# Second-layer attention operands permuted at their write to DRAM, the first split shared by two engines, and expert sends with waits

## The chip, the cores and the metric

The kernel runs on one core of a Trainium2 chip. The metric is device time in microseconds (us) of one execution; lower is better. SP is the engine that issues the plain transfers, GpSimd (POOL) issues the indirect ones.

## The reference

Two transformer layers on x of shape (4, 512, 128), float32, 16 heads of dimension 8. Each layer normalizes x and adds an attention and a feed-forward branch to it. The second layer's attention takes heads by a plain reshape, and its feed-forward is a top-2 mixture of 8 experts with a capacity. Cut to what matters:

```python
def layer0(x):
    xn = layernorm(x)
    q, k, v = split(xn @ qkv_w.T + qkv_b)            # heads of 8 columns
    attn = softmax(q @ k.T / sqrt(8)) @ v
    return x + attn @ proj_w.T + proj_b + (silu(xn @ wg.T) * (xn @ wu.T)) @ wd.T

def layer1(x):
    xn = layernorm(x)
    q = (xn @ Wq.T + bq).reshape(B, 16, S, 8)        # a head is 32 tokens x 128 columns
    ...                                              # k, v alike; scores masked by 64 x 64 blocks
    top_p, top_i = top_k(softmax(xn @ gate_w.T), 2)
    out = sum(comb[:, e] * expert_e(xn) for e in range(8))   # at most 320 tokens per choice and expert
    return x + attn_out + out
```

In the second layer head h is made of tokens 32h to 32h + 31; its 512 positions are (token t, column block c), 16 blocks to a token, and its 8 dimensions are the columns of a block. So a head's operand rows gather columns from 16 blocks and 32 tokens.

## The kernel before, in words

**Units.** The work is eight units, one for each layer and sequence: units 0 to 3 are the first layer, 4 to 7 the second (`B` = 4, `U` = 8). A unit has 16 slots. In each slot TensorE makes two pairs of score products for the unit (`score_mms`, L767), ScalarE their exponentials (L998), TensorE the value products (`value_mms`, L783), and for the next unit two pairs of products (`max_mms`, L752) whose row maxima VectorE reduces (L1158). The maxima run ahead: the first 24 pairs (`LEAD`) come before unit 0, so the maxima of unit u begin at slot 4 of unit u - 1. All of these share three pairs of PSUM banks, taken in turn by one fixed list (`taken`, `take_pair`).

**Operands.** Queries and keys come as float32 out of a projection (`qk_mm`, L713, copied to `qk_f` by ScalarE at L984) and are split into three bfloat16 parts: cast, subtract, cast, subtract (`parts`, L544 to L556; VectorE for unit 0, GpSimd for the later units). SP writes the parts into six slots of `z_dram` in DRAM, `[slot, 128, 512]`, three transfers a side (`operand_writes`, L404), and reads them back as rows of 48 partitions by head into `QO` and `KO`, which lie in two halves of the partitions with 8 heads each. For the first layer that is one transfer for each side and half (`operand_reads_0`, L418; `first_reads` for unit 0). For the second layer a row is put together from 16 runs of 32 elements (64 bytes), one transfer for each head and side: 16 for each half (`operand_reads_1`, L439 to L449), and behind each half one transfer of mask rows for the first three such units (L454). Rows 56 to 58 of `QO` are the negative row maxima, split in three by GpSimd (`split_max`), transposed, copied by ScalarE (`maxima_copy`, L991) and put into place by SP (`max_rows`, L456 to L460), four heads of each half at a time.

**SP's order** is written out by hand. In unit u, with p = u + 2 and n = u + 1 (`sync_unit`, L463): maxima rows of unit u, second half; the writes of p; the reads of p (for the second layer only the first half); maxima rows of n, first half; then the second half of the reads of p. In unit 6 it first loads the expert tokens (`load_places`, L372) and their metadata. TensorE waits for the first half of the maxima rows at the start of a unit (`tensor_unit`, L936), for the second half at slot 8, and for all rows of a unit's operands and mask at its first maxima pair (`max_mms`, L742 to L744).

**Experts.** Tokens are scattered to their expert's places by indirect transfers of GpSimd (`scatter`, L528), the experts run inside units 6 and 7, and results go back by five indirect transfers for each expert (`send_results`, L532 to L540). For experts 0 to 2 each of the five waits for one more exponential. When all are sent, SP loads the results (`load_results`, L395), they are added, and the output is stored. ScalarE's copy of expert e's results waits for the sends of e - 2 (`result_copy`, L1031).

**Start.** VectorE first makes constant rows (`rows_setup`, L1292 to L1297), then the statistics of x, and after the first projections the two sides' parts for unit 0, one after the other.

Of the kernel before, what the change touches and what calls it, by code (L numbers as in the profile page):

```python
# [6 lines left out]
BF16 = mybir.dt.bfloat16  # L7
# [10 lines left out]
def build(nc, x, wq, wk, wv, bq, bk, bv, wo, bo, wg_T, wu_T, wd_T, src_blocks, tgt_blocks, router_T, eg_T, eu_T,  # L18
# [27 lines left out]
    z_dram = [[nc.dram_tensor(f"z{i}_{side}", (6, P, S), BF16, kind="Internal").ap() for side in range(2)]  # L46
              for i in range(2)]
    x_places = nc.dram_tensor("x_places", (N_PLACES + 2 * T, ROW), F32, kind="Internal").ap()

    y_tokens = nc.dram_tensor("y_tokens", (2 * T + N_PLACES, D), F32, kind="Internal").ap()  # L50

    with ExitStack() as ctx:
# [198 lines left out]

        Z_WRITES, M_DMAS = 3, 2

# [22 lines left out]
        def reads_of(u):  # L276

            return 16 * sum(4 if layer(v) == 0 else 32 for v in range(u % 3, u + 1, 3))

# [124 lines left out]
        def operand_writes(sp, p, side):  # L404
            if p >= 2 and side == 0:
                sp.wait_ge(qk_rows[(p - 2) % 3], reads_of(p - 2))
                if p == 2:
                    for landed in first_rows:
                        sp.wait_ge(landed, 16 * 4)
            for i in range(3):  # L410
                sp.wait_ge(part_ready[side], 3 * p + i + 1)
                a, z, step = SLOTS[i][side]
                dst = z_dram[p % 2][side].rearrange("s m t -> m s t")[:, a:z:step, :]
                n = len(range(a, z, step))
                sp.dma_start(dst, part[i][:, side, :].unsqueeze(1).to_broadcast([P, n, S])).then_inc(
                    z_written[side], 16)

        def operand_reads_0(sp, p):  # L418
            if p >= 3:
                sp.wait_ge(exp_done, 32 * (p - 2))  # L420
            for half in range(2):
                for side, t in ((0, QO), (1, KO)):
                    if half == 0:
                        sp.wait_ge(z_written[side], 16 * Z_WRITES * (p + 1))
                    src = z_dram[p % 2][side].rearrange("s (d h) t -> (s d) h t", h=H)
                    sp.dma_start(t[p % 3][64 * half:64 * half + PROD_ROWS],
                                 src[:, 8 * half:8 * half + 8, :]).then_inc(qk_rows[p % 3], 16)

        def first_reads(sp):

            for side, a, n, landed in ((0, 0, 2, first_rows[0]), (0, 2, 2, first_rows[1]), (1, 0, 2, first_rows[0]),
                                       (1, 2, 2, first_rows[1]), (0, 4, 4, qk_rows[0]), (1, 4, 4, qk_rows[0])):
                sp.wait_ge(z_written[side], 16 * Z_WRITES)
                src = z_dram[0][side].rearrange("s (d h) t -> (s d) h t", h=H)
                for half in range(2):
                    sp.dma_start((QO, KO)[side][0][64 * half:64 * half + PROD_ROWS, a:a + n],
                                 src[:, 8 * half + a:8 * half + a + n, :]).then_inc(landed, 16)

        def operand_reads_1(sp, p, half):  # L439

            if half == 0:
                for side in range(2):
                    sp.wait_ge(z_written[side], 16 * Z_WRITES * (p + 1))
                sp.wait_ge(exp_done, 32 * (p - 2))
            for j in range(8):
                for side, t in ((0, QO), (1, KO)):
                    rows = t[p % 3][64 * half:64 * half + PROD_ROWS, j, :]
                    src = z_dram[p % 2][side].rearrange("s (d c) (h t) -> h (s d) c t", c=H, t=32)[8 * half + j]
                    sp.dma_start(rows.rearrange("p (c t) -> p c t", c=H), src).then_inc(qk_rows[p % 3], 16)  # L449
            if p < B + 3:  # L450
                sp.wait_ge(mask_ready, 1)
                dst = QO[p % 3][64 * half + MASK_ROW:64 * half + MASK_ROW + NB]
                src = mask_q[:].rearrange("p c b t -> p (c b t)").unsqueeze(1).to_broadcast([NB, 8, S])
                sp.dma_start(dst, src).then_inc(mask_rows, 16)  # L454

# [7 lines left out]
        def sync_unit(sp, u):  # L463
# [8 lines left out]
            if p < U:  # L472
                operand_writes(sp, p, 0)
                operand_writes(sp, p, 1)
                if u < 2:
                    for dst, src in expert_loads[0:2] if u == 0 else expert_loads[2:3]:
                        sp.dma_start(dst, src).then_inc(experts_loaded, 16)
                if layer(p) == 0:
                    operand_reads_0(sp, p)
                else:  # L480
                    operand_reads_1(sp, p, 0)
            if u == U - 2:
# [4 lines left out]
            if u == U - 2:  # L487
                load_places(sp, 7)
            if p < U and layer(p) == 1:
                operand_reads_1(sp, p, 1)  # L490
            if u < 2:
# [40 lines left out]
        def send_results(pool, e):  # L532
# [3 lines left out]
            for j in range(JE):  # L536
                if e < 3:

                    pool.wait_ge(exp_done, 2 * result_slot(e) + 2 + j)
                pool.indirect_dma_start(out=y_tokens[:], out_offset=bass.IndirectOffsetOnAxis(  # L540
                    ap=meta[:].bitcast(I32)[:, e, j, 0:1], axis=0), in_=y_sb[e % 2][:, j, :],
                    in_offset=None).then_inc(y_sent[e % 2], 16)

        def parts(eng, p, side):  # L544
# [3 lines left out]
            if p >= 1:  # L548
                eng.wait_ge(z_written[side], 16 * Z_WRITES * p)
            eng.tensor_copy(part[0][:, side, :], f).then_inc(part_ready[side], 1)  # L550
# [4 lines left out]
            eng.wait_ge(part_ready[side], base + 2)  # L555
            eng.tensor_tensor(part[2][:, side, :], f, part[1][:, side, :], ALU.subtract).then_inc(part_ready[side], 1)  # L556

        def split_max(pool, u, a):
# [170 lines left out]
        def value_bias(pe):  # L729

            pe.wait_ge(proj_loaded, 16 * 3)
            pe.matmul(ps[:, PV_BANK, 0:D], b_v0[:].to_broadcast([P, P]), w_proj[0][:], start=True, stop=True).then_inc(
                v_bias_ps, 1)
# [242 lines left out]
        def xnT_copy(act, p, bank):  # L976
            act.wait_ge(xnT_ps, p + 1)
            act.copy(xnT[p % 4][:], ps[:, bank, :]).then_inc(xnT_ready, 1)

        def qk_copy(act, p, side, bank):  # L980
            act.wait_ge(qk_ps, 2 * p + side + 1)
            if p >= 1:
                act.wait_ge(part_ready[side], 3 * p)
            act.activation(qk_f[:, side, :], ps[:, bank, :], ACT.Identity,  # L984
# [410 lines left out]
        def _(sp):  # L1395
# [14 lines left out]
            operand_writes(sp, 1, 1)  # L1410
            operand_reads_0(sp, 1)
            max_rows(sp, 0, 0)
# [38 lines left out]
        def _(dve):  # L1451
            rows_setup(dve)
            statistics(dve, 0)
# [3 lines left out]
            statistics(dve, 1)  # L1457
            parts(dve, 0, 0)
            parts(dve, 0, 1)
            read_v(dve, 0, 5)  # L1460
# [9 lines left out]
        def _(act):  # L1470
            act.wait_ge(zeros, 1)
            act.activation(warm[:], eps_t[:], ACT.Exp).then_inc(warmed, 1)
            xnT_copy(act, 0, SIDE)
            qk_copy(act, 0, 0, PV_BANK)
            qk_copy(act, 0, 1, 4)
            xnT_copy(act, 1, SIDE)
            qk_copy(act, 1, 0, SIDE)
# [7 lines left out]
        def _(pe):  # L1485
# [10 lines left out]
            value_bias(pe)  # L1496
            pe.wait_ge(v_read, 1)
            for q in range(20):
                max_mms(pe, q)
# [60 lines left out]
```

## Time and profile before

| | us |
|---|---|
| median of 3 runs | 526.23 |
| lowest, highest | 525.78, 526.65 |
| the profiled execution | 523.88 |
| its span | 521.8 |
| granted TensorE clock, mean share | 0.953 |

| engine | busy us | share of the span |
|---|---|---|
| PE (TensorE) | 455.7 | 87% |
| DVE (VectorE) | 400.0 | 77% |
| ACT (ScalarE) | 330.0 | 63% |
| POOL (GpSimd) | 267.7 | 51% |

The span runs from the first to the last instruction of the profiled execution; the execution's own time is a little longer. Times in rows are counted from the span's start. A timeline row gives start, duration, engine, line, operation, output and inputs, and in brackets how long the engine was idle before it and what ended that. "SPq" and "PEld" are SP's transfer issues and TensorE's weight loads.

### The profile page before, as it was taken

Reading aid. Unit: us, or ns where it says so; the run is one execution under the profiler, and the core shown is the slowest. Engines: PE = TensorE matmul, PEld = TensorE weight load, DVE = VectorE, ACT = ScalarE, POOL = GpSimd, SP = SyncE. Lnnn points to the kernel's source line nnn. Section 1 sums busy time; section 2 is a strip of 40 time slices with the busy share of each in tenths; the row PEclk is TensorE's granted clock in tenths of the full one; section 3 lists DMA queues with packets and bytes.
Section 4 is the critical chain, followed back from the end, with each engine's and each line's share of the span. In section 5 each row is a group of like instructions: output and inputs, shape, how many; then the busy total and the mean of one; then the engine's idle time right before and its main releaser. Section 6 shows DMA issues by size and latency. Waiting matters only on the chain.

```text
span 521.8 us, 9469 instructions
## 1 busy us (share of the span) xinstructions
PE 455.7 (87%) x3442; PEld 177.4 (34%) x3442; DVE 400.0 (77%) x558; ACT 330.0 (63%) x435; POOL 267.7 (51%) x503
## 2 busy tenths in 40 slices
PE   3555989999999999999999988987899999999963
PEld 1201223324432443243324222221245453555512
DVE  4699789986999699969995988798886777723304
ACT  2201677775777677857775777777766567577561
POOL 6781085723535473786478658874202233163344
PEclk9855899999999999999999999999999999999995
DMA  3796439434820361645262626264721111010026
GB/s 86 232 234 103 76 118 271 153 137 155 170 96 10 124 64 14 67 134 70 23 68 84 122 30 68 98 116 65 101 55 36 41 54 50 2 52 16 31 79 192
DMA packets 140734, 48.27 MB, mean 93 GB/s; under 512 B 109954, under 2 KB 135058, under 8 KB 139858
## 3 DMA queue, kind: packets, MB, share of 16 engines
q1 hardware_dynamic: 138386, 42.93, 39.0%
q0 software_dynamic: 2304, 4.76, 2.7%
q8 instruction: 27, 0.44, 0.3%
q14 instruction: 17, 0.14, 0.1%
HBM read 22.81 MB, written 23.14 MB: 88 GB/s over the span
## 4 chain that ended last, share of the span: by engine, by line
PE 54%; DVE 19%; ACT 10%; issue 9%; SPq 5%; DMA 2%; POOL 0%; ACTq 0%; POOLq 0%; DVEq 0%
PE ps L783 14%; DVE mx L1158 12%; PE ps L767 9%; PE ps L752 7%; ACT PT L998 6%; SPq L449 4%; PE ps L832 4%; PE ps L824 3%; PE ps L713 2%; PE ps L825 2%; PE ps L807 2%; PE ps L847 2%; PE ps L844 2%; PE ps L808 2%; PE ps L791 1%
## 5 line engine op out<-in xcount | busy, mean ns | idle before, releaser
L1158 DVE TENSOR_REDUCE mx<-ps 128x2 f32<-128x1024 f32 x256 | 307.7, 1222 | 58.3 <-PE ps L752 54.7
L998 ACT ACTIVATE PT<-ps 128x1024 f32<-128x1024 f32 x256 | 258.8, 1025 | 108.3 <-PE ps L767 102.4
L783 PE MATMUL ps<-PT,Vp 128*32 128x512 f32 x1024 | 138.1, 612 | 4.5 <-ACT PT L998 4.4
L752 PE MATMUL ps<-KO,QO 48*128 48x512 bf16 (+1 forms) x512 | 103.9, 404 | 33.5 <-ACT PT L998 15.7
L767 PE MATMUL ps<-QO,KO 59*128 59x512 bf16 x512 | 100.0, 389 | 1.5 <-DVE mx L1158 1.1
L540 POOL DMA_INDIRECT y_tokens<-expert_io,meta x40 | 38.6, 964 | 67.4 <-ACT expert_io L1033 52.4
L767 PEld LDWEIGHTS ps<-QO,KO 59*128 59x128 bf16 x512 | 24.5, 93 | 137.6 <-issue 75.2
L1180 DVE SCALAR_TENSOR_TENSOR th<-th,ps 128x320 f32<-128x320 f32 (+1 forms) x56 | 25.5, 456 | 31.9 <-ACT th L1018 31.6
L752 PEld LDWEIGHTS ps<-KO,QO 48*128 48x128 bf16 (+1 forms) x512 | 25.6, 96 | 63.1 <-ACT PT L998 29.7
L528 POOL DMA_INDIRECT x_places<-xe,place_i x32 | 31.9, 996 | 20.4 <-ACT PT L998 14.6
L565 POOL CAST mp<-mx 128x32 bf16<-128x32 f32 x16 | 3.4, 212 | 72.8 <-DVE mx L1158 68.9
L783 PEld LDWEIGHTS ps<-PT,Vp 128*32 128x32 f32 x1024 | 20.3, 108 | 45.7 <-issue 39.5
L1018 ACT ACTIVATE th<-ps 128x320 f32<-128x320 f32 (+1 forms) x56 | 23.1, 418 | 11.9 <-PE ps L824 6.5
L1196 DVE SCALAR_TENSOR_TENSOR h_all<-th,ps 128x320 f32<-128x320 f32 (+1 forms) x56 | 25.7, 459 | 1.9
L824 PE MATMUL ps<-expert_io,eg 128*128 128x320 f32 x64 | 24.4, 463 | 1.5 <-DVE h_all L1196 0.6
L991 ACT COPY mT<-ps 24x512 bf16<-24x512 bf16 x16 | 8.9, 559 | 24.9 <-PE ps L759 24.9
L511 POOL TENSOR_SCALAR xe<-xs,mv,rstd 128x128 f32<-128x128 f32 x28 | 22.2, 802 | 2.3 <-DMA x_places<-xe,place_i 1.7
L1033 ACT ACTIVATE expert_io<-ps,meta 128x128 f32<-128x128 f32 x40 | 11.2, 372 | 18.0 <-PE ps L832 18.0
L825 PE MATMUL ps<-expert_io,eu 128*128 128x320 f32 x64 | 22.4, 432 | 0.0
L832 PE MATMUL ps<-ed,h_all 128*128 128x128 f32 x160 | 19.4, 276 | 1.2 <-DVE h_all L1196 1.2
L832 PEld LDWEIGHTS ps<-ed,h_all 128*128 128x128 f32 x160 | 18.9, 192 | 3.0 <-DVE h_all L1196 1.7
L1164 DVE RECIPROCAL rden<-ps 128x32 f32<-128x32 f32 x16 | 5.6, 349 | 17.2 <-PE ps L791 17.2
(167 smaller groups left out, 494.6 us busy)
## 6 DMA issues: line engine op xcount, KB each, us to landing
z<-part SPq DMA_DIRECT2D x16, 384.0 KB, 2.6
z<-part SPq DMA_DIRECT2D x16, 256.0 KB, 3.0
QO<-z SPq DMA_DIRECT2D x64, 48.0 KB, 2.7
KO<-z SPq DMA_DIRECT2D x64, 48.0 KB, 2.9
x_places<-expert_io SPq DMA_DIRECT2D x2, 1300.0 KB, 7.3
expert_io<-x_places SPq DMA_DIRECT2D x8, 320.0 KB, 3.5
QO<-z SPq DMA_DIRECT2D x6, 384.0 KB, 11.9
KO<-z SPq DMA_DIRECT2D x6, 384.0 KB, 12.5
```

The costliest lines, as they stand in the source:

```text
L528: pool.indirect_dma_start(out=x_places[:], out_offset=bass.IndirectOffsetOnAxis(ap=place_i[:, b, t, k:k + 1], axis=0), in_=xe[p % 2][:, t, ...
L540: pool.indirect_dma_start(out=y_tokens[:], out_offset=bass.IndirectOffsetOnAxis(ap=meta[:].bitcast(I32)[:, e, j, 0:1], axis=0), in_=y_sb[e ...
L752: mm = pe.matmul(ps[:, 2 * pair + half, :], rows_of(QO[u % 3], half, 2 * s + jj, rows, (qt, qt + 1)), rows_of(KO[u % 3], half, 2 * s + jj, ...
L767: mm = pe.matmul(ps[:, 2 * pair + half, :], rows_of(KO[u % 3], half, 2 * s + jj, ROWS, (k, k + 1)), rows_of(QO[u % 3], half, 2 * s + jj, R ...
L783: last = pe.matmul(ps[32 * g:32 * g + 32, PV_BANK, :], Vp[u % 2][:, k, head(s, g), :], PT[:, (2 * t + g % 2) % 4, g // 2, :], start=(s % 2 ...
L824: pe.matmul(ps[:, 2 * pair, 0:HALF], eg[:, e, cols], x_T, start=True, stop=True).then_inc(gate_ps[1], 1)
L825: pe.matmul(ps[:, 2 * pair + 1, 0:HALF], eu[:, e, cols], x_T, start=True, stop=True).then_inc(up_ps[1], 1)
L832: last = pe.matmul(across(pair, j * P, (j + 1) * P), h1_T[:, e % 2, i, j * P:(j + 1) * P], ed[:, e, i, :], start=(i == 0), stop=(i == EB - 1))
L998: act.activation(PT[:, e % 4], ps[:, 2 * pair:2 * pair + 2, :], ACT.Exp).then_inc(exp_done, 1)
L1158: dve.tensor_reduce(mx[:, a, qt, col:col + 5:4], ps[:, 2 * pair:2 * pair + 2, :], AX_X, ALU.max, negate=True).then_inc(max_read, 1)
L1180: dve.scalar_tensor_tensor(out=t, in0=t, scalar=1.0, in1=gate, op0=ALU.add, op1=ALU.mult).then_inc(gate_done[L], 1)
L1196: dve.scalar_tensor_tensor(out=dst, in0=t, scalar=0.5, in1=up, op0=ALU.mult, op1=ALU.mult).then_inc(h_ready[L], 1)
```

## The change

It has three parts.

1. For second-layer units the parts are written to a second tensor, `z_heads`, of shape (16 heads, 6 slots, 128, 32): one transfer for each slot, 6 a side, each of 128 partitions x 16 runs of 64 bytes. A head's row is then 16 x 32 elements, 1 KB, in one piece, and the operands are read by four transfers a unit, like the first layer's, all ahead of the maxima rows of the next unit, the two mask transfers too.
2. In the start, ScalarE makes the first cast of each side from PSUM and the second casts from `qk_f`; VectorE keeps the subtractions. The constant rows are made after the second statistics. TensorE waits for ScalarE's first casts before it writes those PSUM banks again.
3. The waits between the sends of an expert's results go from experts 0 to 2 to experts 0 to 6; expert 6's five sends wait for 0, 0, 1, 1 and 2 further exponentials.

```diff
+    z_heads = [[nc.dram_tensor(f"z_heads{i}_{side}", (H, 6, P, 32), BF16, kind="Internal").ap() for side in range(2)]
+               for i in range(2)]
...
         def reads_of(u):
-            return 16 * sum(4 if layer(v) == 0 else 32 for v in range(u % 3, u + 1, 3))
+            return 16 * 4 * len(range(u % 3, u + 1, 3))
+
+        def writes_of(p):
+            return 16 * sum(3 if layer(v) == 0 else 6 for v in range(p + 1))
...
                 sp.wait_ge(part_ready[side], 3 * p + i + 1)
                 a, z, step = SLOTS[i][side]
+                if layer(p) == 1:
+                    for slot in range(a, z, step):
+                        dst = z_heads[p % 2][side].rearrange("h s m t -> s m h t")[slot]
+                        sp.dma_start(dst, part[i][:, side, :].rearrange("p (h t) -> p h t", h=H)).then_inc(
+                            z_written[side], 16)
+                    continue
...
-        def operand_reads_0(sp, p):
+        def operand_reads(sp, p):
...
+                    if layer(p) == 0:
+                        src = z_dram[p % 2][side].rearrange("s (d h) t -> (s d) h t", h=H)
+                    else:
+                        src = z_heads[p % 2][side].rearrange("h s (d c) t -> (s d) h (c t)", c=H)
                     sp.dma_start(t[p % 3][64 * half:64 * half + PROD_ROWS],
                                  src[:, 8 * half:8 * half + 8, :]).then_inc(qk_rows[p % 3], 16)
+            if B <= p < B + 3:
+                sp.wait_ge(mask_ready, 1)
+                for half in range(2):
+                    dst = QO[p % 3][64 * half + MASK_ROW:64 * half + MASK_ROW + NB]
+                    src = mask_q[:].rearrange("p c b t -> p (c b t)").unsqueeze(1).to_broadcast([NB, 8, S])
+                    sp.dma_start(dst, src).then_inc(mask_rows, 16)
...
-        def operand_reads_1(sp, p, half):
...
-            for j in range(8):
-                for side, t in ((0, QO), (1, KO)):
-                    rows = t[p % 3][64 * half:64 * half + PROD_ROWS, j, :]
-                    src = z_dram[p % 2][side].rearrange("s (d c) (h t) -> h (s d) c t", c=H, t=32)[8 * half + j]
-                    sp.dma_start(rows.rearrange("p (c t) -> p c t", c=H), src).then_inc(qk_rows[p % 3], 16)
...
-                if layer(p) == 0:
-                    operand_reads_0(sp, p)
-                else:
-                    operand_reads_1(sp, p, 0)
+                operand_reads(sp, p)
...
-            if p < U and layer(p) == 1:
-                operand_reads_1(sp, p, 1)
...
-                if e < 3:
+                if e < E - 1:
-                    pool.wait_ge(exp_done, 2 * result_slot(e) + 2 + j)
+                    pool.wait_ge(exp_done, 2 * result_slot(e) + 2 + (j if e < E - 2 else j // 2))
...
+        def first_rest(dve, side):
+            f = qk_f[:, side, :]
+            dve.wait_ge(qk_f_ready, side + 1)
+            dve.wait_ge(part_ready[side], 1)
+            dve.tensor_tensor(f, f, part[0][:, side, :], ALU.subtract).then_inc(rest_ready[side], 1)
+
+        def third_part(dve, side):
+            dve.wait_ge(part_ready[side], 2)
+            dve.tensor_tensor(part[2][:, side, :], qk_f[:, side, :], part[1][:, side, :], ALU.subtract).then_inc(
+                part_ready[side], 1)
...
+        def first_casts(act, side):
+            bank = (PV_BANK, 4)[side]
+            act.activation(part[0][:, side, :], ps[:, bank, :], ACT.Identity, bias=(b_q, b_k)[side][0][:]).then_inc(
+                part_ready[side], 1)
+
+        def second_casts(act, side):
+            act.wait_ge(rest_ready[side], 1)
+            act.copy(part[1][:, side, :], qk_f[:, side, :]).then_inc(part_ready[side], 1)
...
         def _(dve):
-            rows_setup(dve)
             statistics(dve, 0)
...
             statistics(dve, 1)
-            parts(dve, 0, 0)
-            parts(dve, 0, 1)
+            rows_setup(dve)
+            for side in range(2):
+                first_rest(dve, side)
+            for side in range(2):
+                third_part(dve, side)
...
             qk_copy(act, 0, 0, PV_BANK)
+            first_casts(act, 0)
             qk_copy(act, 0, 1, 4)
+            first_casts(act, 1)
+            for side in range(2):
+                second_casts(act, side)
...
             pe.wait_ge(proj_loaded, 16 * 3)
+            pe.wait_ge(part_ready[0], 1)
...
             pe.wait_ge(v_read, 1)
+            pe.wait_ge(part_ready[1], 1)
             for q in range(20):
```

## Rows read from the trace of the kernel before

**Rows 1.** The page: the span, and the chain that ended last, by line.

```profile
span 521.8 us, 9469 instructions
...
PE ps L783 14%; DVE mx L1158 12%; PE ps L767 9%; PE ps L752 7%; ACT PT L998 6%; SPq L449 4%; PE ps L832 4%; PE ps L824 3%; PE ps L713 2%; PE ps L825 2%; PE ps L807 2%; PE ps L847 2%; PE ps L844 2%; PE ps L808 2%; PE ps L791 1%
```

**Rows 2.** Waits, 190 to 380 us: total us, times, longest us.

```profile
PE ps L752 <- DMA QO<-mask_q: 2.1, 2, 1.4
...
PEld ps L767 <- DMA QO<-mT: 0.8, 2, 0.5
PEld ps L814 <- DMA expert_io<-x_places: 0.5, 1, 0.5
```

**Rows 3.** Timeline of ScalarE: output copies, o_T copies and K copies, units 2 to 5.

```profile
211.42 0.58 ACT L1004 COPY o_sb<-ps 128x512 f32<-128x512 f32 x1
221.33 0.58 ACT L1042 COPY o_T<-ps 128x512 f32<-128x512 f32 x1
224.72 0.68 ACT L984 ACTIVATE qk_f<-ps,b_k 128x512 f32<-128x512 f32 x1
...
265.04 0.58 ACT L1004 COPY o_sb<-ps 128x512 f32<-128x512 f32 x1
...
279.03 0.68 ACT L984 ACTIVATE qk_f<-ps,b_k 128x512 f32<-128x512 f32 x1
...
316.41 0.58 ACT L1004 COPY o_sb<-ps 128x512 f32<-128x512 f32 x1
...
326.33 1.01 ACT L1045 COPY o_T<-ps 128x512 f32<-128x512 f32 x1
330.99 0.68 ACT L984 ACTIVATE qk_f<-ps,b_k 128x512 f32<-128x512 f32 x1
```

**Rows 4.** Timeline of SP, units 3 to 5: operand writes, maxima rows, one fetch's end.

```profile
229.37 4.90 SPq L415 DMA_DIRECT2D z<-part  x6
...
257.82 1.53 SPq L460 DMA_DIRECT2D QO<-mT  x2
...
270.63 0.64 SPq L449 DMA_DIRECT2D KO<-z  x1
271.31 0.79 SPq L454 DMA_DIRECT2D QO<-mask_q  x1
...
284.04 3.84 SPq L415 DMA_DIRECT2D z<-part  x6
...
309.75 1.53 SPq L460 DMA_DIRECT2D QO<-mT  x2
...
335.64 4.01 SPq L415 DMA_DIRECT2D z<-part  x6
...
358.24 1.54 SPq L460 DMA_DIRECT2D QO<-mT  x2
```

**Rows 5.** Busy times by window, during a fetch: engines, clock, DMA share, GB/s.

```profile
237.00:251.00 14.00, 13.79 (x214) 6.01 (x212) 13.83 (x34) 9.98 (x13) 10.76 (x29) 1.00 0.63 65
```

**Rows 6.** DMA issues: operation, count, KB each, median us to landing.

```profile
z<-part SPq DMA_DIRECT2D x16, 384.0 KB, 2.6
...
QO<-z SPq DMA_DIRECT2D x64, 48.0 KB, 2.7
...
xs<-in_x SPq DMA_DIRECT2D x4, 256.0 KB, 3.2
```

**Rows 7.** Timeline of the start: SP and VectorE.

```profile
0.79 0.44 SPq L1280 DMA_DIRECT2D xs<-in_x  x1
...
2.43 1.91 DVE L1297 CAST key_rows<-ident 8x512 bf16<-8x512 f32 x1 [0.71 <-POOL ident_bf L1289]
...
14.79 0.69 DVE L556 TENSOR_TENSOR part<-qk_f,part 128x512 bf16<-128x512 f32 x1
...
18.24 1.85 SPq L436 DMA_DIRECT2D QO<-z  x4
```

**Rows 8.** Timeline of GpSimd: the first send of the last expert.

```profile
498.24 0.96 POOL L540 DMA_INDIRECT y_tokens<-expert_io,meta  x1 [2.12 <-ACT expert_io L1033]
```

More of the change, by code:

```diff
@@ L250, in build @@
         SLOTS_U = 16
-        Z_WRITES, M_DMAS = 3, 2
+        M_DMAS = 2
         PAIRS_U, LEAD = 32, 24
@@ L423, in operand_reads_0 @@
                     if half == 0:
-                        sp.wait_ge(z_written[side], 16 * Z_WRITES * (p + 1))
-                    src = z_dram[p % 2][side].rearrange("s (d h) t -> (s d) h t", h=H)
+                        sp.wait_ge(z_written[side], writes_of(p))
+                    if layer(p) == 0:
+                        src = z_dram[p % 2][side].rearrange("s (d h) t -> (s d) h t", h=H)
+                    else:
+                        src = z_heads[p % 2][side].rearrange("h s (d c) t -> (s d) h (c t)", c=H)
                     sp.dma_start(t[p % 3][64 * half:64 * half + PROD_ROWS],
                                  src[:, 8 * half:8 * half + 8, :]).then_inc(qk_rows[p % 3], 16)
+            if B <= p < B + 3:
[4 more added lines that the diff above has]
+                    sp.dma_start(dst, src).then_inc(mask_rows, 16)
         def first_reads(sp):
@@ L432, in first_reads @@
                                        (1, 2, 2, first_rows[1]), (0, 4, 4, qk_rows[0]), (1, 4, 4, qk_rows[0])):
-                sp.wait_ge(z_written[side], 16 * Z_WRITES)
+                sp.wait_ge(z_written[side], writes_of(0))
                 src = z_dram[0][side].rearrange("s (d h) t -> (s d) h t", h=H)
@@ L437, in first_reads @@
                                  src[:, 8 * half + a:8 * half + a + n, :]).then_inc(landed, 16)
-        def operand_reads_1(sp, p, half):
[L441 to L444, printed above, removed]
-            for j in range(8):
-                for side, t in ((0, QO), (1, KO)):
-                    rows = t[p % 3][64 * half:64 * half + PROD_ROWS, j, :]
-                    src = z_dram[p % 2][side].rearrange("s (d c) (h t) -> h (s d) c t", c=H, t=32)[8 * half + j]
-                    sp.dma_start(rows.rearrange("p (c t) -> p c t", c=H), src).then_inc(qk_rows[p % 3], 16)
[L450 to L454, printed above, removed]
         def max_rows(sp, u, a):
@@ L548, in parts @@
             if p >= 1:
-                eng.wait_ge(z_written[side], 16 * Z_WRITES * p)
+                eng.wait_ge(z_written[side], writes_of(p - 1))
             eng.tensor_copy(part[0][:, side, :], f).then_inc(part_ready[side], 1)
@@ L1410, in _ @@
             operand_writes(sp, 1, 1)
-            operand_reads_0(sp, 1)
+            operand_reads(sp, 1)
             max_rows(sp, 0, 0)
```

## The prediction

> **What bounds the kernel now.** I read the page first, then the waits, then the stages around the change. The profiled execution took 523.88 us, of which 521.8 us is the span [rows 1]. The chain by line has TensorE's matmuls in front, then VectorE's maxima (L1158) and ScalarE's exponentials (L998); no engine alone sets the pace, they hand PSUM banks to each other. One entry is no arithmetic: SP's issues at L449 hold 4.3% of the chain [rows 1]. L449 is the loop that fetches the second layer's operands. An entry in the chain says only that the work was late somewhere, not by how much, so I asked for waits. Between 190 and 380 us TensorE stood 2.1 us before the maxima's matmuls (L752) for the last transfers of that fetch, in two waits; 0.5 us for the first expert's tokens, which SP fetches behind it; and 0.8 us for the rows of maxima [rows 2]. These are small beside 522 us: a long fetch ends only just late.
>
> What the waits are worth is read from the distance between two ScalarE copies. From the output copy that ends a unit to the K copy of the next unit: 13.30 us in unit 3 (224.72 - 211.42), 13.99 in unit 4 (279.03 - 265.04), 14.58 in unit 5 (330.99 - 316.41). In unit 5 the o_T copy between them takes 1.01 instead of 0.58 us, which is 0.43 of its excess [rows 3]. So the late fetch cost 0.69 in unit 4 and 0.85 in unit 5.
>
> **The change, part by part. The fetch.** Now a second-layer unit has 6 writes and 32 reads of 48 KB by SP, in two groups of 16, the second one behind the maxima's rows; a group's last read starts at 270.63, its mask rows at 271.31 [rows 4], and the matmuls need them three to four slots into the unit. After the change 12 writes and 4 reads are issued, and everything stands ahead of the maxima's rows of the next unit. The pieces of 64 B don't vanish: 32 x 768 reads become 12 writes of 128 partitions x 16 heads = 2,048 pieces, 24,576 either way. They move from reading to writing, from the end of the chain to its start.
>
> What goes: 0.69 + 0.85 us, and in unit 6 the wait for the expert's tokens, 0.5 us, since SP has then been free for some time. I take 2.0 us. Upper bound: all waits of the three rows, 3.4 us; lower bound: nothing, if another wait stands just behind.
>
> What the writes cost: no row shows a write of 64 B. The nearest row is the same pieces read: from 237 to 251 us sixteen reads of 768 pieces (12,288) kept the 16 DMA engines busy for 0.63 of 14 us, 0.63 x 14 x 16 / 12,288 = 11.5 ns each, with whatever else ran counted in [rows 5]. I take 11.5 ns, because source and destination change places and the piece stays the same. A write of 2,048 is 128 per engine, 1.47 us. The upper row is the pace at which the reads really went: 0.68 us from one issue to the next for 48 per engine [rows 4], 14.2 ns, or 1.81 us a write.
>
> Then the clock of unit 5, the tightest. Its writes start at 335.64 [rows 4]; the twelfth is issued 11 x 1.47 = 16.2 us later and lands after 2.6 us, as the writes of 384 KB do [rows 6], and 0.4 more for its longer stay: 354.8. Three reads that wait for it, 1.85 / 4 = 0.46 us each [rows 7], end at 356.2. Behind them SP issues the maxima's rows, which are ready at 358.24 [rows 4]: 2.0 us to spare. In unit 4, with two mask issues of 0.79 more, it is 284.04 + 16.2 + 3.0 + 1.4 + 1.6 = 306.2 against 309.75; in unit 3, 251.6 against 257.82; unit 2 has no less. So I put nothing here, but the cover is thin: TensorE already waits for those rows at two unit starts [rows 2], so each us that SP comes late is a us of time. The other queue that counts is the DMA queue itself: in unit 5 the last reads may still move when the maxima's rows enter it; 0 to 1 us, I take nothing.
>
> **The first parts.** VectorE loses its row set-up ahead of the first statistics; the cast ends at 4.34 (2.43 + 1.91) [rows 7], while the x load, SP's first, issued at 0.79 [rows 7], should be there after 3.2 us [rows 6], so 0.3 us comes forward. The set-up then runs while VectorE would wait for the first projections. But the split changes hands four times between ScalarE and VectorE, and ScalarE does both sides' first casts before a second one. Q's third part was ready at 14.79 + 0.69 = 15.48 [rows 7]. Now K's copy and K's first cast, two ScalarE passes of 0.68 us from PSUM [rows 3], come ahead of Q's second cast, 0.58 from SBUF where VectorE's pass was shorter: 15.48 - 0.3 + 1.36 = 16.5 at most, 16.3 as I take it. The reads of Q, started at 18.24 [rows 7], need Q's last write to land: 16.3 + 2 to 2.7 = 18.3 to 19.0. K's reads stand behind Q's four, so whatever K's parts gain buys nothing. What starts later here moves the whole span. I take +0.2 us, bounds -0.3 to +0.8. The new waits of TensorE (value bias, first maxima) are for ScalarE's first casts, which are over before the parts are, and the first maxima need the reads that follow all parts.
>
> **The sends.** Experts 3 to 6 are sent with waits on the exponentials. The last expert's sends, which the tail follows, stay as they are: they start when its results are copied, at 498.24, and GpSimd had been idle for 2.12 us before [rows 8]. Expert 6's wait reaches two exponentials past its own slot at most. Cost and gain zero; if that idle time is gone, each us is one of the tail.
>
> **The sum:** -2.0 + 0.2 = -1.8 us, from 523.9 to 522.1 in the profiled execution. That execution lies 2.35 us below the median of the runs, 526.23, and I carry the same difference over: 524.4 us.
>
> **Rivals. Writes of 64 B are dear** (slower). The place is SP's queue in units 2 to 5: reads that wait for the writes hold the maxima's rows back, and a unit cannot start without them. The spare 2.0 us of unit 5 is gone at 11.5 + 2.0 / (11 x 0.128) = 12.9 ns, and the gain at about 13.5. At 14.2 ns: unit 5's rows go out at 335.64 + 19.9 + 3.4 + 1.4 = 360.3, 2.1 late, unit 4's 0.6 late, with 1 to 2 us in each for reads still ahead in the queue; about 5.7 in all, 530.1 us. At twice 11.5 ns, 23 ns, the lateness is 15.6, 14.1 and twice 11.4 us with some 1.5 each, 58 us, near 582. For it: no write of that size is in the trace, and the spare is thin. Against it: reads of the size ran at 11.5 ns, and large writes land as fast as reads do (2.6 and 2.7 us) [rows 6]. The Trainium skill, "DMA: Bandwidth & Descriptors", Specifications, says that below 512 B a transfer does read-modify-write; no run here shows it for a write, and by that rule the 582 case is the one to expect.
>
> **The fetch was hidden well enough** (no change): the 1.5 us of units 4 and 5 go, but the next wait stands close behind (the o_T copy and the projections of the same slot), or the start loses up to 0.8 us. Then 526.2 less at most 1.0. For it: the waits are below 1.4 us each, and the chain is closely woven. Against it: unit 3, which is the same work without the wait, shows the shorter distance [rows 3].
>
> **How the numbers follow.** The forecast (gain of 1 to 4 us) gets 0.50, no change 0.22, dear writes 0.28, of which 0.18 near 14 ns and 0.10 far above. 0.2%, about 1.05 us, is what a measurement of this kernel can tell from no change. The range begins at 522.0 (3.4 of waits, 0.3 of start, and a little) and reaches to 530.5, past the 14.2 ns case; the far case is left out. The forecast's own range is 522.0 to 525.2.
>
> **What would show it.** Right: twelve writes per second-layer unit, SP some 1.5 us a write, four reads done ahead of the maxima's rows, no wait of L752 for mask rows or K, and units 4 and 5 at 13.3 and 13.7 us between the two copies. At the start: Q's reads within 0.8 us of 18.24, the first maxima later or earlier by the same. The tail unchanged, only earlier. Wrong: a wait of L767 for the maxima's rows that grew at the starts of units 3 to 6, writes at 1.8 us or more, or a first maximum a us later.

## The result and the profile after

The changed kernel takes 540.04 us in the median (538.14 to 542.05), against 524.69 for the kernel before in the same runs: a ratio of 1.0285, 95% interval 1.0264 to 1.0305. It is slower, and slower than the range that was forecast. The profiled execution has a span of 540.3 us where before it was 521.8 [rows 1]. It took 542.47 us, 2.4 above the median, so the 18.5 us of loss that the traces show are more than the 15.4 between the medians.

The page of the profile after; its sections are the span, the chain by line, one group of instructions, and issues with KB and us to landing:

```profile
span 540.3 us, 9388 instructions
...
PE ps L796 13%; DVE mx L1182 10%; PE ps L780 9%; PE ps L765 6%; DMA QO<-mT 5%; ACT PT L1022 4%; PE ps L837 3%; SPq L423 3%; PE ps L725 3%; PE ps L845 3%; PE ps L838 2%; PE ps L820 2%; PE ps L860 2%; PE ps L821 1%; PE ps L857 1%
...
L780 PE MATMUL ps<-QO,KO 59*128 59x512 bf16 x512 | 101.4, 394 | 14.5 <-DMA QO<-mT 13.2
...
QO<-z_heads SPq DMA_DIRECT2D x8, 384.0 KB, 7.2
KO<-z_heads SPq DMA_DIRECT2D x8, 384.0 KB, 7.5
```

SP's issues of the fetch have left the chain, as they should: 4% at L449 before [rows 1], none now, though the writes (L423) hold 3%. A new entry has come in: `DMA QO<-mT`, the maxima's rows on their way. L780 is the score product of a unit, L767 before. TensorE stood 13.2 us before it for those rows. The waits between 190 and 400 us say how often (total, times, longest; compare [rows 2]):

```profile
PEld ps L780 <- DMA QO<-mT: 15.0, 4, 7.4
PE ps L780 <- DMA QO<-mT: 13.2, 4, 6.9
...
POOL xe L511 <- DMA x_places<-xe,place_i: 5.5, 2, 2.9
...
PE ps L772 <- POOL mp L583: 1.8, 1, 1.8
```

Four waits, one at the start of each of the units 3 to 6: 0.85, 1.07, 4.30 and 6.95 us. Here is SP in units 4 and 5 (compare [rows 4]), and TensorE at the two long waits:

```profile
285.67 18.16 SPq L423 DMA_DIRECT2D z_heads<-part  x12
303.93 2.56 SPq L442 DMA_DIRECT2D QO<-z_heads  x1
308.48 0.32 SPq L442 DMA_DIRECT2D KO<-z_heads  x1
308.85 0.47 SPq L442 DMA_DIRECT2D QO<-z_heads  x1
309.36 0.47 SPq L442 DMA_DIRECT2D KO<-z_heads  x1
309.88 1.52 SPq L449 DMA_DIRECT2D QO<-mask_q  x2
313.05 30.08 SPq L465 DMA_DIRECT2D QO<-mT  x4
343.24 19.18 SPq L423 DMA_DIRECT2D z_heads<-part  x12
362.51 1.25 SPq L442 DMA_DIRECT2D QO<-z_heads  x1
366.01 0.32 SPq L442 DMA_DIRECT2D KO<-z_heads  x1
366.38 0.47 SPq L442 DMA_DIRECT2D QO<-z_heads  x1
366.89 0.47 SPq L442 DMA_DIRECT2D KO<-z_heads  x1
367.40 1.47 SPq L465 DMA_DIRECT2D QO<-mT  x2
```

```profile
320.39 0.61 PE L780 MATMUL ps<-QO,KO 59*128 59x512 bf16 x2 [4.30 <-DMA QO<-mT]
...
377.23 0.61 PE L780 MATMUL ps<-QO,KO 59*128 59x512 bf16 x2 [6.95 <-DMA QO<-mT]
```

SP issues the rows nearly when they are ready: in unit 4 at 313.05, right after ScalarE's copy of them (312.47, 0.56 us long), in unit 5 at 367.40, 0.6 after it. But an issue is not an arrival. The four reads of unit 5 land, by the semaphores of the trace (counters that a transfer raises as its data arrive), at 369.21, 371.75, 374.53 and 377.15, some 2.6 us apart; the rows behind them arrive at 377.2. A read that takes SP 0.47 us to issue keeps the DMA queue five times as long.

The loss by stages, from the starts of ScalarE's exponentials (us; a unit runs from its first exponential to the next unit's; "rows first" and "early scatters, old start" are experiments below):

| kernel | first exponential | unit 0 | 2 | 3 | 4 | 5 | 6 |
|---|---|---|---|---|---|---|---|
| before | 50.7 | 51.7 | 53.3 | 53.6 | 51.0 | 48.8 | 73.8 |
| after | 50.8 | 52.3 | 54.2 | 54.8 | 55.7 | 56.8 | 76.3 |
| rows first | 50.4 | 52.0 | 53.3 | 53.6 | 51.7 | 48.5 | 75.5 |
| early scatters, old start | 50.7 | 51.4 | 53.3 | 53.6 | 50.1 | 48.3 | 73.8 |

Units 1 and 7 agree within 0.1 us; the tail behind unit 7 is 0.5 us longer than before. The waits make 13.2 of 18.5. Two further costs follow from the same jam. The first is the clock. In windows (bounds, length, busy time and count of PE, PEld, DVE, ACT, POOL, then granted clock, DMA share, GB/s) around the two long waits:

```profile
310.00:320.00 10.00, 4.60 (x36) 1.08 (x36) 5.21 (x5) 4.56 (x6) 5.57 (x13) 0.89 0.90 130
320.00:324.00 4.00, 3.61 (x16) 0.47 (x16) 1.23 (x1) 1.15 (x2) 3.20 (x11) 0.50 0.00 0
366.00:376.00 10.00, 3.59 (x28) 0.58 (x21) 4.86 (x4) 3.79 (x5) 1.91 (x2) 0.82 1.12 160
376.00:380.00 4.00, 2.77 (x12) 0.33 (x12) 1.23 (x1) 1.02 (x1) 0.82 (x1) 0.50 0.04 9
380.00:386.00 6.00, 5.73 (x28) 1.46 (x24) 3.16 (x3) 3.45 (x4) 1.09 (x2) 0.50 0.08 25
```

After TensorE stood 4.30 and 6.95 us, its granted clock is 0.50 (1.2 of 2.4 GHz), and the first slots of the next unit pay: unit 5's first slot 4.9 us instead of 3.5, unit 6's first two 8.8 instead of 6.1. That is about 4 us. The second cost is GpSimd's scatter of tokens. While the writes run it lands late, GpSimd waits 2.87 us for it before it can fill the tile `xe` again, and so it splits the maxima later and TensorE waits for the split:

```profile
298.86 3.15 POOL L511 TENSOR_SCALAR xe<-xs,mv,rstd 128x128 f32<-128x128 f32 x4 [2.87 <-DMA x_places<-xe,place_i]
...
310.40 0.25 POOL L583 TENSOR_TENSOR mp<-mr,mp 128x32 bf16<-128x32 f32 x1
```

GpSimd waited 0.21 us at this place before. It costs unit 4's slot 13 1.45 us. What was forecast as gain did come: the two ScalarE copies of [rows 3] are 13.31 us apart in unit 4 (267.79 and 281.10), 13.87 in unit 5 (324.79 and 338.66), forecast 13.3 and 13.7, and no wait for mask rows is left.

### The profile page after: what moved, and what is told of

Same layout as the page of the kernel before. It is cut to its first block, busy times and chain, and to the rows that moved or that the text cites. A ratio compares the mean times of both kernels' runs of the same rounds, so it can differ in the third digit from the quotient of the medians.

```text
span 540.3 us, 9388 instructions
## 1 busy us (share of the span) xinstructions
PE 459.9 (85%) x3442; PEld 176.6 (33%) x3442; DVE 396.7 (73%) x554; ACT 332.2 (61%) x439; POOL 266.6 (49%) x503
## 4 chain that ended last, share of the span: by engine, by line
PE 51%; DVE 15%; DMA 10%; ACT 8%; issue 7%; SPq 5%; POOL 3%; ACTq 0%; POOLq 0%; DVEq 0%
PE ps L796 13%; DVE mx L1182 10%; PE ps L780 9%; PE ps L765 6%; DMA QO<-mT 5%; ACT PT L1022 4%; PE ps L837 3%; SPq L423 3%; PE ps L725 3%; PE ps L845 3%; PE ps L838 2%; PE ps L820 2%; PE ps L860 2%; PE ps L821 1%; PE ps L857 1%
## 5 line engine op out<-in xcount | busy, mean ns | idle before, releaser
L796 PE MATMUL ps<-PT,Vp 128*32 128x512 f32 x1024 | 140.4, 619 | 5.1 <-ACT PT L1022 4.4
L765 PE MATMUL ps<-KO,QO 48*128 48x512 bf16 (+1 forms) x512 | 105.6, 410 | 30.2 <-ACT PT L1022 14.0
L780 PE MATMUL ps<-QO,KO 59*128 59x512 bf16 x512 | 101.4, 394 | 14.5 <-DMA QO<-mT 13.2
L780 PEld LDWEIGHTS ps<-QO,KO 59*128 59x128 bf16 x512 | 24.6, 93 | 155.1 <-issue 73.7
L577 POOL CAST mp<-mx 128x32 bf16<-128x32 f32 x16 | 3.4, 211 | 75.5 <-DVE mx L1182 71.6
```

Source lines behind the costliest of these rows:

```text
L765: mm = pe.matmul(ps[:, 2 * pair + half, :], rows_of(QO[u % 3], half, 2 * s + jj, rows, (qt, qt + 1)), rows_of(KO[u % 3], half, 2 * s + jj, ...
L780: mm = pe.matmul(ps[:, 2 * pair + half, :], rows_of(KO[u % 3], half, 2 * s + jj, ROWS, (k, k + 1)), rows_of(QO[u % 3], half, 2 * s + jj, R ...
L796: last = pe.matmul(ps[32 * g:32 * g + 32, PV_BANK, :], Vp[u % 2][:, k, head(s, g), :], PT[:, (2 * t + g % 2) % 4, g // 2, :], start=(s % 2 ...
```

## The experiments

Ratios are to the kernel before on the same chip, with 95% intervals. Theory A is that the maxima's rows queue behind long reads, theory B that the 64-byte writes cost the time (the rival on record).

**Rows first.**

```diff
+                if layer(p) == 1:
+                    max_rows(sp, n, 0)
                 operand_reads(sp, p)
...
-            if n < U:
+            if n < U and (p >= U or layer(p) == 0):
```

> Theory A (the maxima's rows of the next unit stand behind four reads that take 2.3 to 2.7 us each in the DMA queue): with the rows ahead of the reads, TensorE's waits for them at the starts of units 3 to 6 (13.2 us together) are gone, the fall of the granted clock to 0.50 behind the two long ones too, and the reads, now in SP's queue behind the wait for the rows, still land before the slot that needs them. About 16 us less than the changed kernel, so between 522.5 and 525.5 us, at or just under the kernel before. Theory B (the writes of 64 B cost the time): the writes stay as they are, so at least 10 us of the 15 stay, 535 or more.

Measured: 527.26 us, 1.0074 (1.0055 to 1.0092). The same waits view:

```profile
POOL xe L513 <- DMA x_places<-xe,place_i: 6.3, 2, 3.3
...
PEld ps L829 <- DMA expert_io<-x_places: 2.6, 2, 1.7
...
PE ps L774 <- POOL mp L585: 2.0, 1, 2.0
...
PEld ps L782 <- DMA QO<-mT: 0.8, 2, 0.5
```

The waits for the rows are those of before again [rows 2], and the fall of the clock is gone with them. Theory A holds, and B falls: the writes are the same. But 3.6 us are left of which I expected 1.8 at most: the scatter still comes late (slot 13 of unit 4 is 4.4 us instead of 2.8), and in unit 6 the first expert's load, L829, makes slot 4 6.0 us instead of 4.3. The jam had more victims than the rows.

**The old fetch, with the new start and sends.** The writes go back to `z_dram` too; the cut shows the reads.

```diff
-                operand_reads(sp, p)
+                if layer(p) == 0:
+                    operand_reads_0(sp, p)
+                else:
+                    operand_reads_1(sp, p, 0)
...
+            if p < U and layer(p) == 1:
+                operand_reads_1(sp, p, 1)
```

> Only the start and the sends are changed. Both theories put the whole loss down to the fetch: within 0.5 us of the kernel before (the first exponential of the changed kernel came 0.1 us later, its tail was as long). Rival: the slower second slot of unit 0 (4.8 against 4.05 us) belongs to the start and is not made up later: 0.5 to 0.9 us slower than before.

Measured: 524.62 us, 1.0025 (1.0011 to 1.0039), 0.9 us more than the median before: outside the half microsecond expected. That is the rival's amount, but not in the rival's place: the second slot of unit 0 was 3.7 us in the profiled execution. The start and the sends were then tried one by one (below).

**Reads of 32 rows instead of 48.**

```diff
-                    sp.dma_start(t[p % 3][64 * half:64 * half + PROD_ROWS],
-                                 src[:, 8 * half:8 * half + 8, :]).then_inc(qk_rows[p % 3], 16)
+                    rows = PROD_ROWS if layer(p) == 0 else 32
+                    sp.dma_start(t[p % 3][64 * half:64 * half + rows],
+                                 src[0:rows, 8 * half:8 * half + 8, :]).then_inc(qk_rows[p % 3], 16)
```

> The second layer's reads fetch 32 of the 48 rows of each half; the rows of the last two slots are left as they were (left out of the computation: two of the six products). If the time of a read goes by its bytes, each lands 1.6 to 1.7 us after the one before it instead of 2.3 to 2.7. If it goes by the memory ports of the partitions it writes to (48 partitions of one half put 8 on some ports and 4 on others, 32 put 4 on each): 1.2 to 1.3 us. Theory A then: four reads are 3.2 to 4.5 us shorter, so the rows of units 3 and 4 come in time, those of unit 5 nearly, those of unit 6 2 to 4 us late instead of 7: 526 to 531 us. Theory B: the writes are the same, 537 or more.

Measured: 527.55 us, 1.0077 (1.0055 to 1.0098), one wait of 1.6 us for the rows left. Landings in unit 2 at 200.17, 201.40, 202.59: 1.2 us a read. Two thirds of the bytes take half the time. So the length of the reads is the lever; why 48 rows take so long is taken up again below.

**Reads by halves**, as before: the first half ahead of the rows, the second behind.

```diff
-                operand_reads(sp, p)
+                operand_reads(sp, p, (0, 1) if layer(p) == 0 else (0,))
...
+            if p < U and layer(p) == 1:
+                operand_reads(sp, p, (1,))
```

> The reads by halves as before: first half ahead of the maxima's rows, second half and its mask rows behind. Theory A: the queue ahead of the rows is about 5 us shorter. The waits at units 3 and 4 (1 us) go, that of unit 5 (4.3) goes, that of unit 6 (7.0) shrinks to 1 to 3: 525 to 529 us, and above the kernel with the rows first by 1 to 4. Theory B: 537 or more.

Measured: 526.43 us, 1.0051 (1.0033 to 1.0070). Inside the range, but not above the kernel with the rows first (the two intervals overlap). In the profiled executions the reads start earlier, so the last scatter is clear of them sooner (the first expert's load goes out at 371.28 instead of 374.13), unit 6's slot 4 stays at 4.3 us, and that outweighs the 1.0 us lost at unit 5's end.

**Plain writes, 1 KB in one piece**, which leaves out the permutation; everything else as changed.

```diff
-                        dst = z_heads[p % 2][side].rearrange("h s m t -> s m h t")[slot]
-                        sp.dma_start(dst, part[i][:, side, :].rearrange("p (h t) -> p h t", h=H)).then_inc(
-                            z_written[side], 16)
+                        dst = z_heads[p % 2][side].rearrange("h s m t -> (h s m t)").rearrange(
+                            "(s m c) -> s m c", s=6, m=P)[slot]
+                        sp.dma_start(dst, part[i][:, side, :]).then_inc(z_written[side], 16)
```

> The changed kernel with its twelve writes kept, but each as 128 rows of 1 KB in one piece instead of 2,048 pieces of 64 B (this leaves out the permutation: the second layer's operands are in a wrong order). The reads, their order in SP's list and their size are the same. Theory A (four reads of 2.5 us each in front of the maxima's rows): in units 2 to 4 the writes were over in time anyway, but now they end some 12 us sooner in each unit, so the reads are over before the rows are ready, and the waits for the rows go: 523 to 527 us. So the writes' length matters too, through the time at which the reads start. Theory B (the 64-B writes as such are what costs): the same 523 to 527. Theory C (the reads disturb wherever they stand): still over 530. This run tells C from A and B, and by its unit 4 whether the scatter of the tokens (2.9 us late behind the writes) comes in time once the writes are short: its slot 13 back from 4.2 to 2.8 us.

Measured: 531.4 us, 1.0152 (1.0120 to 1.0184). This missed my expectation and taught most. The waits:

```profile
POOL xe L511 <- DMA x_places<-xe,place_i: 13.0, 2, 6.5
...
PE ps L772 <- POOL mp L583: 4.0, 2, 2.9
...
PEld ps L780 <- DMA QO<-mT: 0.3, 1, 0.3
```

The reads are over when the rows come: in unit 5 K's first read goes out 9.1 us after the first write, not 22.8. But now GpSimd's scatter is on its way while they run, and GpSimd waits 6.5 us for it, twice. Theory C holds in that form: the ten microseconds of reads delay whoever comes next.

**Plain writes and the rows first**, the two diffs together.

> The same plain writes (permutation left out), with the maxima's rows ahead of the reads. Against the kernel with the rows first alone (1.0074 of before) this takes away only the length of the writes. If the scatter that waits behind the writes costs what unit 4's slot 13 shows (4.4 instead of 2.8 us), 1.5 us less: 525 to 526, with slot 13 at 2.8; unit 6's slot 4 (6.0 instead of 4.3), which I put down to the last scatter behind the four reads, stays long.

Measured: 524.95 us, 1.0029 (1.0012 to 1.0046); slot 13 at 2.8, unit 6's slot 4 at 5.9 us. Both slots are as expected: the length of the writes costs the scatter of unit 4, the reads cost the first expert's load.

**Early scatters**, on top of the rows first.

```diff
-                pool.wait_ge(exp_done, 2 * (SLOTS_U * u + slot + i) + 1)
+                pool.wait_ge(exp_done, 2 * (SLOTS_U * u + slot + i // step) + 1)
...
-                    scatter(pool, n, (3,), u, 7)
+                    scatter(pool, n, (3,), u, 6, 2)
...
-                scatter(pool, p, (1, 2, 3), u, 12)
+                scatter(pool, p, (1, 2, 3), u, 12, 2)
```

> The rows first, and the last scatters issued earlier: the fourth tile's pair without its own exponentials, the last unit's six at two for each slot, so that the last one is issued some 8 us earlier, ahead of the four reads in the queue. If unit 6's slot 4 is long because the first expert's load waits for a scatter that stands behind the reads, it goes from 6.0 to 4.3 us; unit 4's slot 13 loses perhaps 1 of its 1.6 us. 2 to 3 us less than the kernel with the rows first: 0.998 to 1.003 of before. If that slot stays at 6, the wait has another cause.

Measured: 523.2 us, 0.9992 (0.9980 to 1.0004). Both slots are back, 4.3 and 2.8 us. SP's list shows why the first:

```profile
359.56 0.35 SPq L442 DMA_DIRECT2D QO<-z_heads  x1
...
361.01 0.47 SPq L442 DMA_DIRECT2D KO<-z_heads  x1
367.58 1.62 SPq L379 DMA_DIRECT2D expert_io<-x_places  x2
```

With the rows first alone, that load went out at 374.13, when the last scatter had landed (374.11). A scatter issued there at 358.43, before the reads, landed 2.3 us later; the next one, issued at 361.25 among them, 10.8 us later.

**Early scatters with the old start and sends**; against the run before it:

```diff
-                if e < E - 1:
+                if e < 3:
...
-            rows_setup(dve)
-            for side in range(2):
-                first_rest(dve, side)
-            for side in range(2):
-                third_part(dve, side)
+            parts(dve, 0, 0)
+            parts(dve, 0, 1)
...
-            first_casts(act, 0)
```

> As the run with the early scatters, with the start and the sends of the kernel before. If start and sends cost the 1.3 us that the run without the new fetch measured (1.0025), 0.5 to 1.5 us less than the run with the early scatters, at 0.995 to 1.001 of before; if that was the state of TensorE's clock in unit 0 or a stall in unit 5 that any change of the program moves, the same as that run.

Measured: 522.38 us, 0.9980 (0.9966 to 0.9994): the new fetch, without the other two parts and with its neighbours moved, beats both kernels. In the profiled execution it gains 0.9 us in unit 4 and 0.5 in unit 5, where the fetch had been late; the kernel before with the early scatters alone was not run. The interval overlaps that of the run before it, so the start and the sends are not shown to cost anything here.

**The start alone, and the sends alone.** The first is the kernel with the old fetch with `if e < 3` put back as above, the second the kernel before with this edit:

```diff
-                if e < 3:
+                if e < E - 1:
...
-                    pool.wait_ge(exp_done, 2 * result_slot(e) + 2 + j)
+                    pool.wait_ge(exp_done, 2 * result_slot(e) + 2 + (j if e < E - 2 else j // 2))
```

> The kernel before with the changed start alone. The changed start's first exponential came at 50.0 to 50.8 us in eight profiles against 50.7, but the second slot of unit 0 took 4.6 to 5.0 us in five of them against 4.05. If the start is what cost the 1.3 us of start and sends together: 1.001 to 1.004. If not: within 0.1% of before.

> The kernel before with the changed sends alone. By my prediction no effect: within 0.1% of before. If they are what cost the 1.3 us: 1.001 to 1.004, and a wait for the last results at the end of unit 7 shows it.

Measured: 1.0001 (0.9990 to 1.0013) and 0.9997 (0.9986 to 1.0008). Neither costs or gains what can be measured. The 0.25% of the two together has no cause that these runs show; it stays open.

**Why a read of 48 rows takes 2.5 us.** Each read was cut into 32 and 16 rows:

```diff
+                    for r, n in ((0, PROD_ROWS),) if layer(p) == 0 else ((0, 32), (32, 16)):
+                        sp.dma_start(t[p % 3][64 * half + r:64 * half + r + n],
+                                     src[r:r + n, 8 * half:8 * half + 8, :]).then_inc(qk_rows[p % 3], 16)
```

> The changed kernel, each of the four reads of a second-layer unit as two transfers, the first 32 rows and the last 16. Alone, 32 rows landed 1.2 us apart (256 KB), 48 rows 2.3 to 2.7 (384 KB). Ports theory: the 16 rows go to half as many memory ports as the 32, with as many bytes on each of those, so the 128 KB take as long as the 256 KB, 1.2 us, and the pair 2.4. Bytes theory: the 16 rows take half of the 32 rows' 1.2 us, 0.6, and the pair 1.8. The time of the kernel is told by the sum of the reads: near 540 by the first, 532 to 536 by the second.

Measured: 538.24 us in a single run, so next to no saving, as by the ports theory. The pairs took 2.1 to 2.8 us between landings, 2.4 in the mean, which the ports asked too, but the parts 1.3 to 1.8 and 0.7 to 1.4 us, not 1.2 each. Next, the halves in turn, on the kernel with early scatters and the old start:

```diff
-            for half in range(2):
-                for side, t in ((0, QO), (1, KO)):
+            for side, t in ((0, QO), (1, KO)):
+                for half in range(2):
```

> The kernel with early scatters and the start and sends of before (0.998), its four reads in another order: the two halves of the partitions in turn instead of two transfers to the same half one after the other. Ports theory: neighbours in the queue write to different ports, so they overlap in part, and four reads take 7 to 9 us instead of 10; the kernel stays at 0.996 to 0.998, since little waits for these reads any more. Bytes theory: no change in the reads, 2.3 to 2.7 us each.

Measured: 522.94 us, 0.9975 (0.9963 to 0.9987), also faster than both. The reads did not overlap: in unit 2 they land at 210.76, 213.31, 215.87 and 218.26, 2.5 us apart. The Trainium skill, "SBUF — State Buffer", section "Can I just issue two DMAs to hit both halves?", says that two transfers to the two halves serialize; these landings agree.

Last, reads of other heights, by a row count for each read in the place of `PROD_ROWS`:

```diff
+                    rows = PROD_ROWS if layer(p) == 0 else (48, 24, 40, 32)[2 * half + side]
```

> The changed kernel with reads of 48, 24, 40 and 32 rows in the place of four times 48 (the rows behind them are left as they were, which leaves out part of the products). Between landings, ports theory (a read lasts as long as its fullest memory port: 4 partitions up to 32 rows, 8 from 33 on): 24 rows 1.2 us, 40 rows 2.4, 32 rows 1.2. Bytes theory, from the 1.2 us of 32 rows: 0.9, 1.5 and 1.2. Bytes from the 2.5 us of 48 rows: 1.25, 2.1 and 1.65.

> The same with 48, 40, 16 and 48 rows. Ports theory: 40 rows 2.4 us, 16 rows 1.2, 48 rows 2.4. Bytes theory from 32 rows: 1.5, 0.6 and 1.8; bytes from 48 rows: 2.1, 0.8 and 2.5.

Here a read's time can't be taken from a count of packets: in these runs the packets of one read run beside those of the next. Counted so, 24 rows take 1.2 to 1.4 us and 40 rows 1.7 to 1.9, but the last read of each burst 2.1 to 2.4 us with 32 rows and 3.4 to 3.8 with 48, where such reads took 1.2 and 2.5. The updates of the reads' semaphore in the trace tell more. Four reads of 48 rows give 64, sixteen each. The 48, 24, 40 and 32 rows give 56: one early update for each of the two reads between, and 16, 12, 10 and 16. Between the last update of the 48 rows and the last of the 24 lie 1.0 to 1.2 us, and the tenth update after that, before which the 40 rows can't be there, comes 1.9 to 2.4 us later. For 16 rows the updates of several reads mix, and give no time. Windows inside such reads, with the columns of above (DMA share and GB/s last), of 48 rows in the changed kernel:

```profile
199.50:204.00 4.50, 4.50 (x37) 1.53 (x36) 4.13 (x8) 2.94 (x4) 0.00 (x0) 1.00 1.08 163
```

of 32 rows:

```profile
198.90:199.90 1.00, 1.00 (x12) 0.12 (x4) 1.00 (x2) 0.50 (x1) 0.00 (x0) 1.00 1.11 233
```

of 24 rows, in the first of these runs:

```profile
198.20:199.40 1.20, 1.20 (x11) 0.47 (x14) 0.90 (x2) 0.69 (x2) 0.00 (x0) 1.00 0.68 157
```

of 40 rows, and of the stretch behind it with the 16 rows, in the second:

```profile
252.30:253.90 1.60, 1.60 (x13) 0.34 (x7) 1.56 (x4) 1.09 (x2) 0.98 (x5) 1.00 0.67 196
254.00:254.60 0.60, 0.60 (x4) 0.38 (x2) 0.60 (x1) 0.60 (x2) 0.00 (x0) 1.00 1.10 205
```

Bytes asked 0.9 us for 24 rows and 1.5 for 40, or 1.25 and 2.1 by the pace of 48 rows, at which 32 rows would take 1.65 and took 1.2; ports asked 1.2 and 2.4, which fits. But the DMA share (a packet counts whole where it starts, so it can pass 1) offers another account: 24 and 40 rows leave a third of the engines' time unused. The Trainium skill, "DMA: Bandwidth & Descriptors", section "Why a DMA increments its semaphore by 16 and not by 1", says that a transfer is split over the largest number of engines, up to 16, that divides the slowest dimension of both its sides: 12 for 24 rows, 10 for 40, and 16 for the others. The 12 and 10 updates above agree, and the shares do in kind. Then a busy engine has two rows of 24 as of 32, and four of 40. Estimated from the 1.2 us of 32 rows, that makes 1.2 and 2.4 us without the ports. By the same estimate 48 rows, three to an engine, would take 1.8 us; they took 2.5, with all engines at work, at 163 GB/s where 32 rows moved 233. The ports theory gives 2.4, but it had the halves in turn overlap, and they did not. Why the packets of 48 rows are slow stays open.

## Why the prediction was wrong

**The step that failed** is this sentence of the fetch: "The other queue that counts is the DMA queue itself: in unit 5 the last reads may still move when the maxima's rows enter it; 0 to 1 us, I take nothing." It was 9.8 us from the rows' issue to their arrival. I had counted the four reads by what SP needs to issue them, 1.85 us for four, and the queue needs 10. The trace before could have told me, and I did not ask it. Its first layer has reads of the same size; the page's issues show them:

```profile
QO<-z SPq DMA_DIRECT2D x6, 384.0 KB, 11.9
KO<-z SPq DMA_DIRECT2D x6, 384.0 KB, 12.5
```

These medians warn that a read lands long after its issue, but they are no price of a read: they come from one unit alone, and there SP had issued loads of expert weights just ahead. The price is in the landings of two other bursts, by the semaphores of the same trace: 41.19, 43.46, 46.13 and 48.20 us, and 136.89, 138.90, 141.34 and 143.76, so 2.0 to 2.7 us apart. At (48.20 - 41.19) / 3 = 2.34 us, four take 9.3. Against a spare of 2 us it would have been decisive: unit 5's rows come 354.8 + 9.3 - 358.2 = 5.9 us late by my own clock. The forecast would have been slower than before.

**The mechanism of the slower rival** had the place right (the maxima's rows at the starts of units 3 to 6) and the cause wrong. It priced the writes, and gave the reads still ahead in the queue 1 to 2 us a unit. In the trace 24,576 packets of 64 B a unit take 8 ns in the median and 10 in the mean, where the same pieces read took 11 in both; SP issues a write each 1.5 to 1.6 us, forecast 1.47. The Trainium skill, "DMA: Bandwidth & Descriptors", Specifications, says that below 512 B a transfer does read-modify-write; that such a write would cost twice a read was the prediction's own step from there, and these packets show no such price: they cost no more than the same pieces read.

**The writes' end** was mis-sized by a little: K's read went out 22.8 us after the first write of unit 5, not 19.2: the twelfth write was issued 17.4 us after the first instead of 16.2, and took 5.4 us to land instead of 3.0. That is why SP was 0.6 us late in that unit; the rest is the reads.

**"What goes: 0.69 + 0.85 us"** held in its place (13.31 and 13.87 us), but it was a gain of 1.5 us against a new wait of 13. That GpSimd's scatters, and with them the load of the expert's tokens, are held up by the writes and reads was missing: I listed who waits behind the fetch in SP's list, not who else moves data at that time.

**The start** (+0.2 forecast, -0.3 to +0.8) and **the sends** (0) are as forecast within what the runs can tell: the first exponential came at 50.8 instead of 50.7 us, the two alone measured 1.0001 and 0.9997. Together, with the old fetch, they measured 1.0025, which stays unexplained. **"The fetch was hidden well enough"** is answered by the early scatters: with nobody behind the reads the new fetch, together with the moves that clear its way, is worth 0.2%, 1 us of the 2.0 forecast.

## What to carry to other kernels

Before moving a transfer ahead of another, look up how far apart such transfers land, not how long they take to issue, and multiply by the number issued together; then ask of every engine's transfers, indirect ones too, which would be on their way in that time. Put the small transfer that an engine waits for ahead of the large one that is needed later: moving the rows here was worth 2.1%. The two long waits on TensorE cost their own length and then the clock; those of 0.85 and 1.07 us did not bring it down.

## What the runs showed of the hardware

Writes to DRAM in pieces of 64 B were no dearer than reads of that size (8 against 11 ns a packet in the median, 10 against 11 in the mean). A read of 48 rows of 8 KB took twice as long as one of 32 (2.5 and 1.2 us), and one of 24 rows about as long as one of 32 (1.0 to 1.2 us); its semaphore got 12 updates where the others' got 16, that of 40 rows 10. GpSimd's indirect transfers are held up by SP's reads: a scatter issued among four of them landed after 10.8 us, one just ahead of them after 2.3. Reads issued to the two halves of the partitions in turn did not overlap. After TensorE stood for 4.3 us its granted clock was 0.50 for the next 4 us, after 6.95 us for about 9.
